# Masked attention in 16 blocks: the order of the final maximum, shifts and low halves in the last stage

### What does this kernel compute?

```python
def _L0_gnn_ref(neuron_states, adjacency, Wq, Wk, Wv):
    q = neuron_states @ Wq.T
    k = neuron_states @ Wk.T
    v = neuron_states @ Wv.T
    mask = adjacency.T
    scores = jnp.where(mask, q @ k.T, NEG)       # NEG = -1e30
    attn = jax.nn.softmax(scores, axis=1)
    attn = jnp.where(mask, attn, 0.0)
    return attn @ v

h = jnp.maximum(_layernorm(x, axis=-1), 0.0)     # x: 4096 x 256 float32
x = x + _L0_gnn_ref(h, adj, Wq, Wk, Wv)          # adj: 4096 x 4096 bool
```

### Which lines change?

On VectorE, in stage 15, `max_over_chunks` is issued ahead of the shift of block 14's last group instead of behind it. On TensorE, `turn_max(15)` moves from the middle of group 1 of block 14 to behind that group, and `spread_max(15)` from behind group 1 to the middle of group 2. In `last_stages` the four shifts of block 15 and its low halves, which were three shifts, a low half, a shift, the scaling of block 14's sums and three low halves, become two shifts, then twice a low half and a shift, then the scaling and the last two low halves.

```diff
             def last_stages(b, par):

                 max_over_partitions(b)
-                for g in range(GROUPS - 1):
+                shift(b, par, 0)
+                shift(b, par, 1)
+                for g in range(2, GROUPS):
+                    split_last_p_lo(b, par, g - 2)
                     shift(b, par, g)
-                split_last_p_lo(b, par, 0)
-                shift(b, par, GROUPS - 1)
                 scale_sums(b - 1)
-                for g in range(1, GROUPS):
+                for g in range(GROUPS - 2, GROUPS):
                     split_last_p_lo(b, par, g)
                 finish_last(b)

...
                     if g == GROUPS - 1 and exists(i + 1):
                         split_g_lo(i + 1)
+                    if g == GROUPS - 1 and is_last(i):
+                        max_over_chunks()
                     shift(i - 1, 1 - par, g)
-                max_over_chunks()
+                if not is_last(i):
+                    max_over_chunks()

...
                 weigh(i - 1, 0)
-                weigh(i - 1, 1, lambda: turn_max(i))
-                spread_max(i)
-                weigh(i - 1, 2)
+                weigh(i - 1, 1)
+                turn_max(i)
+                weigh(i - 1, 2, lambda: spread_max(i))
                 weigh(i - 1, 3)
                 for g in range(GROUPS):
                     weigh(i, g)
```

### Where does the old version spend its time?

How to read it: one execution, slowest core, us unless ns; L and a number is a source line. 1 busy time by engine, 2 the same in 40 slices (tenths; PEclk the granted TensorE clock), 3 DMA queues, 4 the chain that set the end, 5 groups by cost and what they waited for, 6 DMA issues and landing times.

```text
span 771.7 us, 15509 instructions
## 1 busy us (share of the span) xinstructions
PE 749.0 (97%) x6726; PEld 665.4 (86%) x6726; DVE 664.5 (86%) x524; ACT 309.8 (40%) x223; POOL 399.5 (52%) x159
## 2 busy tenths in 40 slices
PE   6979999999999999999999999999999999999798
PEld 5868787888888888888888888888888888888687
DVE  6986999898888888898888888988888889888983
ACT  3665344433443244324433343344424432443471
POOL 4224465656546654665556555654566466554430
PEclk8999999999999999999999999999999999999999
DMA  9201120020303021020303002030302002000001
GB/s 310 59 0 28 29 70 1 15 69 1 82 2 83 2 52 31 14 68 0 82 0 82 0 19 62 0 82 0 82 0 56 25 14 69 1 29 2 28 1 42
DMA packets 79587, 30.66 MB, mean 40 GB/s; under 512 B 66496, under 2 KB 79552, under 8 KB 79552
## 3 DMA queue, kind: packets, MB, share of 16 engines
q1 hardware_dynamic: 79552, 30.15, 14.6%
HBM read 25.95 MB, written 4.19 MB: 39 GB/s over the span
## 4 chain that ended last, share of the span: by engine, by line
PE 85%; DVE 10%; DMA 2%; issue 1%; SPq 1%; ACT 0%; DVEq 0%
PE seg_ps L762 38%; PE acc_ps L795 13%; PE acc_ps L797 13%; PE acc_ps L796 13%; DVE group_max L525 4%; PE g_ps L751 2%; DMA edges<-in_adj 2%; DVE score L519 2%; DVE score L543 1%; SPq L252 1%; PE seg_ps L795 1%; PE seg_ps L797 1%; PE seg_ps L796 1%; PE max_ps L778 1%; PE seg_ps L789 1%
## 5 line engine op out<-in xcount | busy, mean ns | idle before, releaser
L311 POOL TENSOR_TENSOR p_lo<-score,p_hi 128x2048 f16<-128x2048 f32 x60 | 245.2, 4087 | 283.7 <-ACT p_hi L418 283.7
L412 ACT ACTIVATE score<-score,log_p_scale,neg_a_norm 128x2048 f32<-128x2048 f32 x64 | 134.0, 2094 | 393.6 <-DVE score L543 393.6
L795 PE MATMUL acc_ps<-v_hi,p_hi 128*128 128x257 f16 x960 | 263.3, 274 | 0.0
L797 PE MATMUL acc_ps<-v_hi,p_lo 128*128 128x257 f16 x960 | 262.2, 273 | 0.0
L796 PE MATMUL acc_ps<-v_lo,p_hi 128*128 128x256 f16 x960 | 261.4, 272 | 0.0
L525 DVE TENSOR_REDUCE group_max<-score 128x256 f32<-128x2048 f32 x64 | 242.8, 3793 | 2.1
L519 DVE COPY_PREDICATED score<-edges,seg_ps 128x1024 f32<-128x1024 uint8 x128 | 167.4, 1310 | 62.8 <-PE seg_ps L762 61.0
L762 PE MATMUL seg_ps<-gT_hi,hT_hi 128*128 128x256 f16 x1024 | 195.9, 273 | 1.9 <-DVE score L519 1.9
L762 PE MATMUL seg_ps<-gT_lo,hT_hi 128*128 128x256 f16 x1024 | 195.7, 273 | 0.0
L762 PE MATMUL seg_ps<-gT_hi,hT_lo 128*128 128x256 f16 x1024 | 195.7, 273 | 0.0
L543 DVE SCALAR_TENSOR_TENSOR score<-max_ps,score 128x2048 f32<-128x2048 f32 x64 | 146.3, 2288 | 5.2 <-PE max_ps L778 3.8
(11 more groups left out here) (89 smaller groups left out, 396.6 us busy)
## 6 DMA issues: line engine op xcount, KB each, us to landing
edges<-in_adj SPq DMA_DIRECT2D x16, 1024.0 KB, 5.9
score<-in_x SPq DMA_DIRECT2D x8, 512.0 KB, 7.6
x_res<-in_x SPq DMA_DIRECT2D x16, 256.0 KB, 5.9
out<-y SPq DMA_DIRECT2D x15, 256.0 KB, 2.2
p_hi<-in_Wq SPq DMA_DIRECT2D x1, 256.0 KB, 3.9
p_hi<-in_Wk SPq DMA_DIRECT2D x1, 256.0 KB, 4.6
p_hi<-in_Wv SPq DMA_DIRECT2D x1, 256.0 KB, 4.8
out<-y SPq DMA_DIRECT2D x2, 128.0 KB, 1.7
```

Source lines behind the costliest of these rows:

```text
L311: pool.tensor_tensor(p_lo[:, chunks, :], score[par][:, chunks, :], p_hi[:, chunks, :], ALU.subtract).then_inc(lo_ready, 1)
L412: act.activation(group, group, ACT.Exp, bias=log_p_scale[:, 0:1], scale=neg_a_norm[:, 0:1]).then_inc(exp_ready, 1)
L795: pe.matmul(sums_ps(b, t)[:, 0:D + 1], p_hi[:, c, tile], v_hi[:, c, 0:D + 1], start=(c == 0), stop=False)
L797: return pe.matmul(sums_ps(b, t)[:, 0:D + 1], p_lo[:, c, tile], v_hi[:, c, 0:D + 1], start=False, stop=(c == CHUNKS - 1))
```

### How long did it take before?

| | before |
|---|---|
| time, median of 3 runs (lowest to highest) | 773.58 us (772.36 to 773.74) |
| the profiled execution: its time, its span | 773.46 us, 771.7 us |
| TensorE (PE) busy | 749.0 us, 97% of the span |
| VectorE (DVE) busy | 664.5 us, 86% |
| GpSimd (POOL) busy | 399.5 us, 52% |
| ScalarE (ACT) busy | 309.8 us, 40% |
| chain that ended last | PE 85%, DVE 10%, DMA 2%, issue 1% |

### What was predicted before the run?

The prediction took TensorE to bound the kernel until its last stage, then block 14's last low half: 739.8 us plus 5 groups of 5.28 us ends at 766.2 to 766.3 against 768.0, gaining 1.7 us: 771.9 us, range 771.1 to 773.1.

### What happened to the run time?

Change in run time: -0.24%.

The kernel takes 771.90 us (median of 22 runs, 768.91 to 773.18) against 773.84 us before (22 runs, 771.51 to 775.47). The ratio is 0.9976 with a 95% interval of 0.9969 to 0.9983: faster by 0.24%, or 1.9 us.

The account below looks back on a forecast made before the run.

Parts of the forecast that it names:

- The main cause: TensorE, last stage: 24 products of group 1's second half, 2.64 us, run inside the 4.9 us wait, leaving about 2.4 us.
- The early maximum frees nothing: VectorE, block 15: maximum some 2.2 us earlier, but block 14's last shift ends at about 731.6, so the transpose starts no earlier.
- Block 14's last low half sets the end: GpSimd, last stage: it ends at about 739.8 us, TensorE waits 2.1 us for it, and 5 groups of 5.28 us follow.
- The clock is kept over two waits of 2.1 to 2.4 us: TensorE, last stage: the clock fell only after 4.9 idle us, so two shorter waits keep it; the second swallows a first loss.
- unfavourable case: Last stage: clock lost after the second wait (1.1 us) and third low half 1.5 us late give 774.5 us; slower 0.05.
- the case that the prediction summed: Last stage with the clock kept: the end moves from 768.0 to 766.2 to 766.3 us, a gain of 1.7 us.

### Why was the prediction right?

The prediction was 771.9 us, faster by 1.7 us; the kernel took 771.90 us, faster by 1.9 us (interval 1.3 to 2.4). That the two times agree to the hundredth is luck: the sum held for a clock that is kept in the last stage, and neither profile of the changed kernel kept it.

**The main cause** is what the prediction named: 24 products of block 14's second group, 2.64 us of work, that used to stand behind the transpose of the final maximum now run inside the wait for it. With TensorE's order changed alone the kernel took 0.9978 of the time before (0.9967 to 0.9989), the whole of the gain; with VectorE's order changed alone it took 1.0004 (0.9995 to 1.0013). TensorE's wait for the transpose fell from 4.9 to 2.2 us with the first and stayed at 4.9 us with the second.

**The early maximum frees nothing: right.** The transpose waits for block 14's last shift as well, and the shift took the place of the maximum. In the trace after it is the shift that ends the wait. When the transposed maximum was given a bank of its own, so that the transpose did not wait for the shift, the kernel was no faster than before the change (ratio 1.0005, 0.9994 to 1.0015).

**Block 14's last low half sets the end: right where the clock holds up to it.** It was to end at 739.8 us, and TensorE was to wait 2.1 us for it. In a second profile of the changed kernel, which reached the stage within 0.04 us of the profile before, it ended at 739.82 us, and the wait was 2.01 us. Block 15's low halves ended at 743.95, 748.35, 753.99 and 757.27 us, against 743.7, 748.3, 754 to 755 and 757 in the prediction. The alternation keeps the first of them in time: without it, in the run with TensorE's order alone, TensorE waited 1.1 us for that one. In the first profile, in which the clock fell before the spread, TensorE waited only 0.34 us for block 14's last low half and then 0.35 us for block 15's first, and this last wait set the end.

**The clock is kept over two waits of 2.1 to 2.4 us: wrong.** This is the step that failed. It was drawn from one row, in which the clock fell only near the end of 4.9 idle us. In both profiles of the changed kernel the granted clock went from 1.00 to 0.50 for 3.3 us, about 1 us after a wait had ended: once behind the first wait (2.34 us), once behind the second (2.01 us). Behind the first, the loss was largely swallowed, as the prediction said it would be: the wait for the low half shrank to 0.34 us, but the spread was late, block 15's first low half came 0.35 us late with it, and the last stage was 1.2 us shorter than before instead of 1.7. Behind the second nothing swallows it: 15 products took 0.21 instead of 0.11 us, which is about 1.6 us, and the stage (49.4 us) was no shorter than before (49.5). The prediction had such a loss in its unfavourable case, at 1.1 us. Taking those 1.6 us off gives 47.8 us, 1.7 us below before, which is the case that the prediction summed. Both profiled executions lie 0.9 to 1.0 us above the median of their runs, so they show the less lucky cases. Among the 22 runs of the changed kernel, the five with a mean granted clock of 0.995 or more took 770.6 us on average, the eleven at 0.990 or 0.991 took 772.5 us. That fits executions that keep the clock, but this mean takes in the first 40 us of the kernel too, where its two profiles show 0.91 and 0.96. How often the clock is kept in the last stage, and whether that alone accounts for the 1.9 us, stays open.

The Trainium skill, on the page "TensorE: Matmul & The Clock Gate", in "Part 1: The HAM clock gate", says that the activity window behind the clock is free-running and does not reset when a kernel starts, and gives this as the reason why the point of a change varies by 500 ns either way. The traces agree that the point varies, but by more than that: one program lost the clock 14.0 us into the last stage in one execution (733.30 less 719.29), behind the first wait, and 22.4 us into it in another (741.10 less 718.67), behind the second. What decides between the two no run here shows.

**What was missed:** the early maximum is not only useless, it has a price. It puts block 14's last shift behind 1.9 us of vector work, and GpSimd's last low half ends 21.1 us into the stage instead of 19.3. The prediction had this delay in its sum as the thing that sets the end, but did not say that leaving the maximum in its place would be faster. With the maximum left in place the kernel took 0.9961 of the time before (0.9947 to 0.9975), against 0.9976 (0.9969 to 0.9983) with the whole change. The intervals overlap, so the 1.2 us between them are likely rather than settled by the times; the 1.85 us by which the low half comes earlier stand in the traces. The new order of shifts and low halves is likely to gain about what the early maximum loses, which would explain why the whole change (0.9976) is no better than TensorE's order alone (0.9978).

### What carries over to other kernels?

When an engine waits for a result, move work of its own into the wait before trying to have the result earlier: half a group of products inside the wait made the whole gain here. Before a result is taken earlier, list everything that its user waits for, and what the step that it displaces feeds: the maximum came 2.2 us earlier for a transpose that could not start, and made a later wait by doing so. Count a TensorE wait of two microseconds as one that may cost the clock, and so more than its own length.

### What did the runs show of the hardware?

- A wait of TensorE far shorter than the 4.88 us in the profile before can cost the clock, and need not: in the profiles of the changed kernel and its variants, waits of 2.01, 2.02 and 2.34 us were followed by 3.3 to 3.4 us at half clock, one of 2.35 us was not, and of two waits of 2.23 us one was and one was not. The clock did not fall during these waits but 0.2 to 1.2 us after work had begun again.
- The price does not follow the length of the wait: 15 or 16 products at half clock behind waits of 2.0 to 2.3 us, 24 behind one of 4.27 us, and 10 behind the one of 4.88 us. In these two long waits the clock fell before the wait ended: about 1.5 us before, from a mean clock of 0.82 over 4.25 us, and about 0.5 us before, from 0.95 over 4.90 us.
